# Rest tiles of a cross-attention kernel: context product in two matmul passes, with a doubled numerator tile in the query load's buffer

## The chip, the cores and the metric

One core of one Trainium2 chip runs the whole kernel. The metric is the device time of one execution in microseconds. The kernel before takes 1444.48 us, the median of 3 runs (1444.4 to 1444.61).

## The reference, cut to what matters

A block of three parts on x (8 batches, 64 queries, 512 wide): cross-attention to a context of 1601 rows per batch, causal self-attention, and a feed-forward part with ternary weights. The change lies in the first:

```python
q = rmsnorm((layernorm(x) @ Wq).reshape(B, Sq, H, D), gq)      # B 8, Sq 64, H 16, D 128
k = rmsnorm((ctx @ Wk).reshape(B, Skv, H, D), gk)              # ctx 8 x 1601 x 256
v = (ctx @ Wv).reshape(B, Skv, H, D)
attn = softmax(einsum('bqhd,bkhd->bhqk', q, k) * D ** -0.5)
out = einsum('bhqk,bkhd->bqhd', attn, v).reshape(B, Sq, H * D) @ Wo
```

Wk is folded into the queries and Wv is applied after the sum over keys, so the loop works on context rows of 256 numbers: scores are ctx times folded queries, and the context sum is exp(scores) transposed times ctx. The key norms need ctx @ Wk as well.

## The kernel before, in words

Every fp32 product is made from parts of fp32r: x = x_hi + x_lo, and a product is three matmuls, hi*hi, hi*lo and lo*hi (`products`, L34 to L38). ScalarE makes the hi part by a cast, VectorE the lo part by a subtraction (`low_part`, L41).

The loop has one step for each of 104 key tiles: 8 batches of 13 tiles of 128 context rows. 1601 = 12 x 128 + 64 + 1, so one tile of each batch is its **rest tile**: 64 rows of the batch's own (half "own") and, in the other half ("single"), the last rows of the four batches of the same parity, one of which is the batch's and the others are masked out by `left_mask`. `rest_at` puts the rest tile at place 12 in batches 0, 1, 2, 4 and 6, at place 10 in batches 3 and 5, and at place 5 in batch 7. In batches 3, 5 and 7 its keys are computed together with those of the even batch before, so that step has no key products of its own.

TensorE's step s (loop at L725) multiplies the keys of tile s in four groups g = 0 to 3 (six matmuls each, into two banks in turn), between them the scores of tile s-1 in two halves, and, since numerators lag 14 tiles behind, the context product of one tile u-1 in two halves c2 = 0 and 1, after g = 2 and g = 3. Each half is 2 x 3 matmuls of 128x512 (`weighted_context`, L680).

ScalarE in one step: squares of the key banks with row sums (L1880; L1874 for group 2), the cast of the context tile `high_cT` (L1777), exp of a ring slot (L1900), p_hi (L1907), cn_hi (L1853), k_log and k_rstd, and in some steps work for the ternary weights. VectorE: subtraction of the column maximum (L1271), p_lo, refinement of k_rstd, run_sum (L1305), scaling of the scores (L1239, in rest tiles L1244 with the mask), run_max (L1262), cT_lo, the key sums k_sum (L1196) and k_mean (L1200), and cn_lo. GpSimd makes two all-reduces over partitions at each turn from a batch to the next: the maximum of a batch whose scores are done (L2270), then the sum of the one whose numerators are done (L2277). Then ScalarE takes the logarithm and the exp of the sum (L1923, L1927).

The order on each engine is written out by the loops over s, nothing is scheduled. Waits are semaphores at counts. SyncE issues the loads in such a loop too (loop at L2467): tile loads a step or two ahead, and the folded queries of the next batches in two halves through one buffer, `fq_raw` (L2411): half 1 of batch b+1 at tile 4 of batch b, half 0 of batch b+2 at its tile 7 (`FQ_STEPS` = 4, 7). ScalarE and VectorE split the two halves of batch b+1 in the steps of tiles 4 and 7 of batch b.

## Time and profile before

| | |
|---|---|
| median of 3 runs | 1444.48 us |
| the profiled execution | 1445.53 us |
| its span | 1443.6 us |
| TensorE busy | 1428.5 us, 99%, 6925 matmuls |
| VectorE, ScalarE, GpSimd busy | 1239.7, 992.6, 149.2 us |
| chain that ended last | TensorE 81%, VectorE 14%, issue 3%, ScalarE 2% |

The page gives for each engine its busy time and share of the span. Matmuls are pipelined, and each is recorded as longer (0.39 us) than the distance from its start to the next start, so the distance between starts is what counts. A timeline row has the start in us from the span's start, the duration, engine, line, operation, names out<-in and shape; in brackets stands the idle time of the engine ahead of it and what ended it, where there was any of note. L42 is the line of `low_part`, shared by all lo parts.

### The profile page before, as it was taken

What the parts mean: (1) busy time and instruction counts of PE and PEld (TensorE: products, weight loads), DVE (VectorE), ACT (ScalarE), POOL (GpSimd) and SP (SyncE); (2) the same over time, 40 slices, a digit from 0 to 9 for tenths busy, and PEclk for the clock granted to TensorE, in tenths of its full rate; (3) what the DMA queues carried; (4) which work ended last, traced back from release to release, by engine and by line L of the source; (5) the groups of instructions that cost most, each with busy time, mean ns of one, the idle gap of its engine ahead of it and who ended that gap; (6) DMA issues with size and microseconds to landing.
All of it is one profiled execution on the core that took longest, in us unless ns stands there. A gap on an engine that the chain in (4) does not pass through costs nothing.

```text
span 1443.6 us, 22391 instructions
## 1 busy us (share of the span) xinstructions
PE 1428.5 (99%) x6925; PEld 1176.1 (81%) x6925; DVE 1239.7 (86%) x1997; ACT 992.6 (69%) x3681; POOL 149.2 (10%) x114
## 2 busy tenths in 40 slices
PE   9999999999999999999999999999999999999999
PEld 7778888888888888888888888888887887888887
DVE  8756888999999999999999999998899899877644
ACT  5676777776777678677777776777676666656432
POOL 2210000002000200020002002000200210011342
PEclk9999999999999999999999999999999999999999
DMA  6542332322232233212321331122211034631000
GB/s 204 179 136 85 100 96 63 92 77 73 78 92 78 70 98 93 74 55 84 103 68 58 106 103 52 63 70 59 70 59 45 19 107 145 237 152 70 25 1 30
DMA packets 105622, 125.17 MB, mean 87 GB/s; under 512 B 10912, under 2 KB 80288, under 8 KB 104352
## 3 DMA queue, kind: packets, MB, share of 16 engines
q1 hardware_dynamic: 98208, 116.40, 26.0%
q10 hardware_dynamic: 7296, 7.34, 1.5%
q8 instruction: 56, 0.92, 0.2%
q14 instruction: 62, 0.51, 0.1%
HBM read 101.59 MB, written 22.12 MB: 86 GB/s over the span
## 4 chain that ended last, share of the span: by engine, by line
PE 81%; DVE 14%; issue 3%; ACT 2%; DMA 0%; POOL 0%; DVEq 0%; ACTq 0%
PE ps L36 25%; PE ps L38 24%; PE ps L37 24%; DVE ring L1271 3%; DVE p_lo L42 2%; PE ps L994 2%; PE ps L995 2%; PE ps L1013 1%; PE ps L1014 1%; DVE ring L1239 1%; ACT ps L1880 1%; DVE k_sum L1196 0%; ACT recip L1923 0%; DVE wq_lo L42 0%; DVE q_rstd L1151 0%
## 5 line engine op out<-in xcount | busy, mean ns | idle before, releaser
L1880 ACT ACTIVATE ps<-ps 128x128 f32<-128x128 f32 x1212 | 316.6, 261 | 118.9 <-PE ps L38 117.2
L36 PE MATMUL ps<-wk_hi,cT_hi 128*128 128x512 f32 x808 | 315.8, 391 | 1.4 <-ACT sq L1874 0.5
L38 PE MATMUL ps<-wk_hi,cT_lo 128*128 128x512 f32 x808 | 314.5, 389 | 0.0
L37 PE MATMUL ps<-wk_lo,cT_hi 128*128 128x512 f32 x808 | 314.4, 389 | 0.0
L1880 ACT ACTIVATION_READ_ACCUMULATOR ps<-ps 128x1 f32 x1212 | 224.5, 185 | 0.0
L36 PEld LDWEIGHTS ps<-wk_hi,cT_hi 128*128 128x128 f32 x808 | 151.7, 188 | 37.1 <-issue 3.4
L38 PEld LDWEIGHTS ps<-wk_hi,cT_lo 128*128 128x128 f32 x808 | 151.7, 188 | 31.7
L37 PEld LDWEIGHTS ps<-wk_lo,cT_hi 128*128 128x128 f32 x808 | 151.7, 188 | 31.1
L36 PE MATMUL ps<-fq_hi,cT_hi 128*128 128x512 f32 x416 | 161.9, 389 | 0.0
L38 PE MATMUL ps<-fq_hi,cT_lo 128*128 128x512 f32 x416 | 161.9, 389 | 0.0
L37 PE MATMUL ps<-fq_lo,cT_hi 128*128 128x512 f32 x416 | 161.8, 389 | 0.0
L36 PE MATMUL ps<-p_hi,cn_hi 128*128 128x512 f32 x400 | 156.0, 390 | 0.6 <-DVE p_lo L42 0.6
L37 PE MATMUL ps<-p_lo,cn_hi 128*128 128x512 f32 x400 | 155.7, 389 | 0.0
L38 PE MATMUL ps<-p_hi,cn_lo 128*128 128x512 f32 x400 | 155.6, 389 | 0.0
L1271 DVE TENSOR_TENSOR ring<-ring,col_max 128x1024 f32<-128x1024 f32 x99 | 143.7, 1455 | 1.4 <-POOL col_max L2270 1.4
L1239 DVE TENSOR_TENSOR ring<-ps,k_rstd 128x1024 f32<-128x1024 f32 x96 | 117.3, 1221 | 27.6 <-PE ps L38 25.0
L42 DVE TENSOR_TENSOR p_lo<-ring,p_hi 128x1024 fp32r<-128x1024 f32 x104 | 135.4, 1303 | 0.0
L1900 ACT ACTIVATE ring<-ring 128x1024 f32<-128x1024 f32 x104 | 109.4, 1052 | 37.8 <-DVE ring L1271 37.6
L2270 POOL PARTITION_ALL_REDUCE col_max<-run_max x8 | 26.6, 3322 | 975.5 <-DVE run_max L1262 975.5
L1907 ACT CAST p_hi<-ring 128x1024 fp32r<-128x1024 f32 x104 | 108.5, 1043 | 8.7 <-PE ps L38 8.7
L1262 DVE TENSOR_TENSOR run_max<-run_max,ring 128x1024 f32<-128x1024 f32 x88 | 107.8, 1225 | 3.0
L1305 DVE TENSOR_TENSOR run_sum<-run_sum,ring 128x1024 f32<-128x1024 f32 x83 | 101.3, 1221 | 2.9 <-ACT ring L1900 2.4
(253 smaller groups left out, 2626.9 us busy)
## 6 DMA issues: line engine op xcount, KB each, us to landing
cT_raw<-in_ctxT SPq DMA_DIRECT2D x96, 128.0 KB, 2.7
cn_raw<-in_ctx SPq DMA_DIRECT2D x96, 128.0 KB, 2.3
row_raw<-in_wgu SPq DMA_DIRECT2D x32, 256.0 KB, 2.8
w_raw<-in_wguT SPq DMA_DIRECT2D x32, 256.0 KB, 2.7
qk_scratch<-folded ACTq DMA_DIRECT2D x8, 896.0 KB, 4.2
fq_raw<-qk_scratch SPq DMA_DIRECT2D x14, 512.0 KB, 3.9
pc_scratch<-pc_out SPq DMA_DIRECT2D x7, 1024.0 KB, 4.2
pc_raw<-pc_scratch SPq DMA_DIRECT2D x8, 896.0 KB, 8.4
```

What stands on the lines that cost most here:

```text
L36: pe.matmul(dst, l_hi, r_hi, start=first, stop=False)
L37: pe.matmul(dst, l_hi, r_lo, start=False, stop=False)
L38: return pe.matmul(dst, l_lo, r_hi, start=False, stop=last)
L42: return dve.tensor_tensor(lo, src, hi.bitcast(F32), ALU.subtract)
L994: pe.matmul(bank(bk)[:, toks], wt[:, blk, k, ws], zT_hi[:, k, toks], start=k == 0, stop=False)
L1239: dve.tensor_tensor(dst, raw, rstd, ALU.mult).then_inc(scaled, 1)
L1262: dve.tensor_tensor(run_max[0:n], run_max[0:n], ring_slot(s), ALU.max).then_inc(maxed, 1)
L1271: dve.tensor_tensor(ring_slot(u), ring_slot(u), top_of[0:n], ALU.subtract).then_inc(shifted, 1)
L1305: dve.tensor_tensor(run_sum[0:n], run_sum[0:n], ring_slot(u), ALU.add).then_inc(summed, 1)
L1880: done = act.activation(head, head, ACT.Square, accum_out=k_sum[:, i, g * GH + h:g * GH + h + 1])
L1900: act.activation(ring_slot(u), ring_slot(u), ACT.Exp).then_inc(exped, 1)
L1907: act.copy(numerators(u)[0], ring_slot(u)).then_inc(p_hi_done, 1)
```

## The change

In the rest tiles of batches 0 to 6 (`STACKED`) the 64 rows of the own half leave the other half of the partitions nearly unused. The context product of such a tile is now made of two passes of 128 rows in place of three. The first multiplies the new tile `rest_twice` (the own half's p_hi, in both halves) with `cn_lo`, the second p_lo with `cn_hi`, and the two halves of cn and p hold different parts: cn_lo holds the own half's hi part in one half and its lo part in the other, p_lo holds the own half's lo part, and in the first 32 rows of the single half, through the column of zeros and ones `whole_row`, minus the numerator's hi part, which meets minus the hi and minus the lo part of the context (`turn_sign`, `rest_part`). The single rows stand in that half three times over, with `left_mask` letting through the copies that are needed and `counted` keeping them from being summed twice.

What is new or moved on each engine:
- TensorE: 4 matmuls for each c2 in place of 6, and it waits for `doubled` as well.
- ScalarE: `rest_own` (own half of the ring slot into `rest_twice`) ahead of p_hi, `rest_other` (that half into the other) one step later ahead of cT_hi, and a copy of the own half into cn_lo behind cn_hi.
- VectorE: cn_lo on 64 partitions, then a scalar_tensor_tensor on cn_hi's single half that waits for that copy; p_lo and run_sum of rest tiles as scalar_tensor_tensor.
- GpSimd: memsets of the marker columns and of the mask ahead of the loop; the very last all-reduce also waits for batch 6's rest product.
- SyncE: `rest_twice` lies in the memory of `fq_raw`. So half 0 of the queries of batch b+1 is loaded at tile 3 of batch b, and for b > 1 behind a wait for the rest product of batch b-2.
- Some semaphores of the later self-attention are merged; the order there stays.

```diff
+        rest_twice = nc.alloc_sbuf_tensor_at("rest_twice", [P, HQ], F32R, offset=keys.at)
         fq_raw = keys.take("fq_raw", [P, HQ])
...
+        STACKED = rest_tile[:B - 1]
...
+                if v in STACKED:
+                    pe.wait_ge(doubled, 2 * (b + 1))
+                    for half in range(2):
+                        hh, dst = slice(half * BANK, (half + 1) * BANK), bank(first + c2 * 2 + half)
+                        pe.matmul(dst, c_lo[:, cc], rest_twice[:, hh], start=False, stop=False)
+                        done = pe.matmul(dst, c_hi[:, cc], lo[:, hh], start=False, stop=t == TT - 1)
+                    done.then_inc(av_mm, 1)
+                    return
...
+                if s in STACKED:
+                    b, (parity, own, single) = tiles[s][0], own_rows(s)
+                    low_part(dve, lo[single], cn_raw[own, i % 3], hi[own]).then_inc(rest_split, 1)
+                    dve.wait_ge(rest_split, b + 1)
+                    dve.wait_ge(own_copied, b + 1)
+                    dve.scalar_tensor_tensor(out=hi[single], in0=cn_raw[single, i % 3], scalar=rest_part[single, parity:parity + 1],
+                                             in1=hi[single].bitcast(F32), op0=ALU.mult, op1=ALU.add).then_inc(cn_lo_done, 1)
+                    return
...
+                if u in STACKED:
+                    parity = tiles[u][0] % 2
+                    dve.scalar_tensor_tensor(out=lo, in0=ring_slot(u), scalar=whole_row[:, parity:parity + 1],
+                                             in1=hi.bitcast(F32), op0=ALU.mult, op1=ALU.subtract).then_inc(p_lo_done, 1)
+                    return
...
-                    dve.tensor_tensor(run_sum[0:n], run_sum[0:n], ring_slot(u), ALU.add).then_inc(summed, 1)
+                    if u in rest_tile:
+                        dve.scalar_tensor_tensor(out=run_sum[:], in0=ring_slot(u), scalar=counted[:, b % 2:b % 2 + 1],
+                                                 in1=run_sum[:], op0=ALU.mult, op1=ALU.add).then_inc(summed, 1)
+                    else:
+                        dve.tensor_tensor(run_sum[0:n], run_sum[0:n], ring_slot(u), ALU.add).then_inc(summed, 1)
...
+                if s in STACKED:
+                    (parity, own, single), (hi, lo) = own_rows(s), context_split(s)
+                    act.activation(hi, cn_raw[:, i % 3], ACT.Copy, scale=turn_sign[:, parity:parity + 1]).then_inc(cn_hi_done, 1)
+                    act.copy(lo[own], cn_raw[own, i % 3]).then_inc(own_copied, 1)
+                    return
...
+            def rest_own(u):
+
+                b, (parity, own, single) = tiles[u][0], own_rows(u)
+                act.wait_ge(exped, u + 1)
+                act.wait_ge(fq_lo_done, min(KC * (b + 3), KC * B))
+                act.copy(rest_twice[own], ring_slot(u)[own]).then_inc(doubled, 1)
+
+            def rest_other(u):
+
+                b, (parity, own, single) = tiles[u][0], own_rows(u)
+                act.wait_ge(doubled, 2 * b + 1)
+                act.copy(rest_twice[single], rest_twice[own].bitcast(F32)).then_inc(doubled, 1)
...
                 key_square(s, 1)
+                for u in slots[:1]:
+                    if u - 1 in STACKED:
+                        rest_other(u - 1)
...
                     for u in slots[-1:]:
+                        if u in STACKED:
+                            rest_own(u)
                         numerator_hi(u)
...
+            pool.wait_ge(av_mm, KC * (rest_tile[B - 2] + 1))
             pool.partition_all_reduce(fq_raw[:], run_max[:], P, bass.bass_isa.ReduceOp.max).then_inc(max_spread, 1)
...
-                if tiles[s][1] == FQ_STEPS[1] and tiles[s][0] + 2 < B:
-                    load_fq(tiles[s][0] + 2, 0)
+                if tiles[s][1] == FQ_STEPS[0] - 1 and 0 < tiles[s][0] < B - 1:
+                    if tiles[s][0] > 1:
+                        sp.wait_ge(av_mm, KC * (rest_tile[tiles[s][0] - 2] + 1))
+                    load_fq(tiles[s][0] + 1, 0)
```

VectorE at the turn of batch 2, from the end of the step of tile 0 into that of tile 1; before:

```order
L1196 TENSOR_REDUCE k_sum<-sq 128x4 [waits k_squared]
L1200 TENSOR_SCALAR k_mean<-k_sum 128x16 [waits k_squared,k_summed]
L42 TENSOR_TENSOR cn_lo<-cn_raw,cn_hi 128x256 [waits cn_hi_done]
L42 TENSOR_TENSOR p_lo<-ring,p_hi 128x1024 [waits p_hi_done]
L1271 TENSOR_TENSOR ring<-ring,col_max 128x1024 [waits max_spread]
```

and now:

```order
L1224 TENSOR_REDUCE k_sum<-sq 128x4 [waits k_squared]
L1228 TENSOR_SCALAR k_mean<-k_sum 128x16 [waits k_squared,k_summed]
L42 TENSOR_TENSOR cn_lo<-cn_raw,cn_hi 64x256 [waits cn_hi_done]
L1210 SCALAR_TENSOR_TENSOR cn_hi<-cn_raw,rest_marks,cn_hi 64x256 [waits own_copied,rest_split]
L1322 SCALAR_TENSOR_TENSOR p_lo<-ring,rest_marks,p_hi 128x1024 [waits p_hi_done]
L1299 TENSOR_TENSOR ring<-ring,col_max 128x1024 [waits max_spread]
```

Between k_sum and the subtraction of the column maximum one operation more stands, on cn_hi, behind two waits, and cn_lo has 64 partitions.

ScalarE at the same turn (the L1880 group, now L1922, are the key squares; L1874, now L1916, the square of group 2's bank); before:

```order
L1874 ACTIVATE sq<-ps 128x512
L1907 CAST p_hi<-ring 128x1024
L1880 ACTIVATE ps,k_sum<-ps 128x128 x4
L1853 CAST cn_hi<-cn_raw 128x256
L1888 ACTIVATE k_log<-k_mean 128x16
L1896 ACTIVATE k_rstd<-k_log 128x16
L1880 ACTIVATE ps,k_sum<-ps 128x128 x8
L1777 CAST cT_hi<-cT_raw 128x256
L1900 ACTIVATE ring<-ring 128x1024
L1923 ACTIVATE recip<-col_sum 128x1024
L1927 ACTIVATE recip<-recip 128x1024
L1874 ACTIVATE sq<-ps 128x512
```

and now:

```order
L1916 ACTIVATE sq<-ps 128x512
L1956 CAST rest_twice<-ring 64x1024
L1949 CAST p_hi<-ring 128x1024
L1922 ACTIVATE ps,k_sum<-ps 128x128 x4
L1892 ACTIVATE cn_hi<-cn_raw,rest_marks 128x256
L1893 CAST cn_lo<-cn_raw 64x256
L1930 ACTIVATE k_log<-k_mean 128x16
L1938 ACTIVATE k_rstd<-k_log 128x16
L1922 ACTIVATE ps,k_sum<-ps 128x128 x8
L1962 CAST rest_twice<-rest_twice 64x1024
L1814 CAST cT_hi<-cT_raw 128x256
L1942 ACTIVATE ring<-ring 128x1024
```

Three operations are new: one cast of 64x1024 ahead of p_hi, one of 64x256 behind cn_hi, and one of 64x1024 ahead of cT_hi and the exp.

SyncE in the steps of tiles 2 and 3 of batch 4; before:

```order
L2460 DMA pc_scratch<-pc_out 128x2048
L2395 DMA cT_raw<-in_ctxT 128x2x128
L2407 DMA cn_raw<-in_ctx 128x256
L2416 DMA w_raw<-in_wguT 128x512
L2494 DMA ternary_scratch<-w_out 128x512
```

and now:

```order
L2541 DMA pc_scratch<-pc_out 128x2048
L2476 DMA cT_raw<-in_ctxT 128x2x128
L2488 DMA cn_raw<-in_ctx 128x256
L2492 DMA fq_raw<-qk_scratch 128x1024
L2497 DMA w_raw<-in_wguT 128x512
L2577 DMA ternary_scratch<-w_out 128x512
```

The query load stands between the context tile's load and that of the weight piece. Before, the corresponding one stood in the step of tile 7 of batch 3.

## Rows read from the trace of the kernel before

**Rows 1.** The page, busy us (share of the span) and instructions of each engine.
```profile
PE 1428.5 (99%) x6925; PEld 1176.1 (81%) x6925; DVE 1239.7 (86%) x1997; ACT 992.6 (69%) x3681; POOL 149.2 (10%) x114
```

**Rows 2.** Timeline of TensorE's matmuls: start, us, engine, line, operation, out<-in.
```profile
623.96 0.39 PE L36 MATMUL ps<-p_hi,cn_hi 128*128 128x512 f32 x1
...
625.32 0.39 PE L36 MATMUL ps<-wk_hi,cT_hi 128*128 128x512 f32 x1
```

**Rows 3.** Timeline of TensorE's weight loads, two of seven turns; idle time before.
```profile
628.31 0.19 PEld L36 LDWEIGHTS ps<-wk_hi,cT_hi 128*128 128x128 f32 x1 [0.53 <-issue]
...
770.38 0.19 PEld L36 LDWEIGHTS ps<-wk_hi,cT_hi 128*128 128x128 f32 x1 [0.74 <-issue]
```

**Rows 4.** Timeline of ScalarE at the turn near 618 us.
```profile
616.00 0.26 ACT L1880 ACTIVATE ps<-ps 128x128 f32<-128x128 f32 x1 [1.19 <-PE ps L38]
...
618.05 0.22 ACT L1888 ACTIVATE k_log<-k_mean 128x16 f32<-128x16 f32 x1 [0.54 <-DVE k_mean L1200]
...
622.55 0.40 ACT L1777 CAST cT_hi<-cT_raw 128x256 fp32r<-128x256 f32 x1
624.61 1.06 ACT L1900 ACTIVATE ring<-ring 128x1024 f32<-128x1024 f32 x1 [1.66 <-DVE ring L1271]
...
627.61 0.58 ACT L1874 ACTIVATE sq<-ps 128x512 f32<-128x512 f32 x1
```

**Rows 5.** Timeline of VectorE at the same turn.
```profile
617.31 0.70 DVE L1200 TENSOR_SCALAR k_mean<-k_sum 128x16 f32<-128x16 f32 x1 [1.81 <-ACT ps L1880]
617.54 0.47 DVE L42 TENSOR_TENSOR cn_lo<-cn_raw,cn_hi 128x256 fp32r<-128x256 f32 x1
617.88 1.22 DVE L42 TENSOR_TENSOR p_lo<-ring,p_hi 128x1024 fp32r<-128x1024 f32 x1
619.01 5.56 DVE L1271 TENSOR_TENSOR ring<-ring,col_max 128x1024 f32<-128x1024 f32 x1
```

**Rows 6.** Timeline of GpSimd at the same turn.
```profile
617.89 7.18 POOL L2277 PARTITION_ALL_REDUCE col_sum<-run_sum  x1
```

**Rows 7.** Timelines of VectorE and GpSimd at the turns of batches 0, 1, 6.
```profile
338.71 0.70 DVE L42 TENSOR_TENSOR cn_lo<-cn_raw,cn_hi 128x256 fp32r<-128x256 f32 x1
...
480.34 0.25 DVE L1200 TENSOR_SCALAR k_mean<-k_sum 128x16 f32<-128x16 f32 x1 [0.93 <-ACT ps L1880]
...
481.80 6.30 POOL L2277 PARTITION_ALL_REDUCE col_sum<-run_sum  x1
...
1135.87 5.56 DVE L42 TENSOR_TENSOR p_lo<-ring,p_hi 128x1024 fp32r<-128x1024 f32 x1
```

**Rows 8.** Busy us (xcount) of each engine from 733.25 us, granted clock, DMA share.
```profile
733.25:758.50 25.25, 25.25 (x113) 20.93 (x112) 24.51 (x44) 18.41 (x74) 0.82 (x1) 1.00 0.32 89
```

**Rows 9.** Timelines of VectorE and GpSimd before and at batch 5's turn.
```profile
1022.28 1.23 DVE L1239 TENSOR_TENSOR ring<-ps,k_rstd 128x1024 f32<-128x1024 f32 x1 [0.23 <-PE ps L38]
...
1033.16 1.28 DVE L1244 SCALAR_TENSOR_TENSOR ring<-ps,left_mask,left_rstd 128x1024 f32<-128x1024 f32 x1 [0.26 <-PE ps L38]
...
1038.56 0.60 DVE L1200 TENSOR_SCALAR k_mean<-k_sum 128x16 f32<-128x16 f32 x1 [1.92 <-ACT ps L1880]
...
1039.12 5.60 DVE L42 TENSOR_TENSOR p_lo<-ring,p_hi 128x1024 fp32r<-128x1024 f32 x1
1044.64 1.21 DVE L1271 TENSOR_TENSOR ring<-ring,col_max 128x1024 f32<-128x1024 f32 x1
...
1039.03 6.19 POOL L2277 PARTITION_ALL_REDUCE col_sum<-run_sum  x1
```

**Rows 10.** Groups of VectorE's instructions, 300 to 1100 us: count, busy, mean ns.
```profile
L1317 DVE SCALAR_TENSOR_TENSOR recip<-pc_out,recip 128x1024 f32<-128x1024 f32 x6 | 7.4, 1226 | 0.2
```

**Rows 11.** SyncE and ScalarE around a query load; the page's DMA issues.
```profile
641.77 0.33 SPq L2407 DMA_DIRECT2D cn_raw<-in_ctx  x1
...
656.37 1.06 ACT L1863 CAST fq_hi<-fq_raw 128x1024 fp32r<-128x1024 f32 x1
...
fq_raw<-qk_scratch SPq DMA_DIRECT2D x14, 512.0 KB, 3.9
```

67 lines of the change are left out of this document (49 added, 18 removed).

## The prediction

> **What bounds the kernel now.** I read the page first: of the 1443.6 us span TensorE is busy 1428.5 [rows 1], and the chain that ended last is 81% TensorE (the table above). In the attention loop a 128x512 matmul starts every 0.227 us without a hole (623.96 to 625.32 is six of them) [rows 2], at a granted clock of 1.00 [rows 8]. The change takes four such matmuls from each of seven rest tiles. 28 x 0.227 = 6.35 us is all that it can give, and it is given only where TensorE does not wait afterwards.
>
> So I next looked for the places where TensorE waits in the loop. There are seven, one for each turn from a batch to the next (I name a turn by the batch whose tile 12 has its context product in it: batch 2's is near 618 us): the first key product of the step of tile 2 (I call it K2) loads its weights 0.53 to 0.74 us after the load before it had ended, where one load otherwise follows the next every 0.227 us [rows 3]. At the turn near 628 us that load is at 628.31, and ScalarE's square of the bank it overwrites ran from 627.61 for 0.58, to 628.19 [rows 4]. K2 starts when ScalarE is through, and not when TensorE is: the 18 matmuls from 623.96 on end their row at 623.96 + 18 x 0.227 = 628.04, so TensorE loses some 0.3 us there already.
>
> Then I followed that chain backwards, in the timelines of ScalarE and VectorE. The square is last of a row without a hole: exp of the next batch's first tile at 624.61, logarithm, exp of the sum, square [rows 4]. The exp waits 1.66 us for VectorE's subtraction, which ran from 619.01 for 5.56 us; 1.22 is its normal time (p_lo, equally large) [rows 5]. In those 5.56 us GpSimd's second all-reduce, 617.89 to 625.07, holds VectorE off [rows 6]: 4.34 us. It took hold when VectorE's p_lo was through. And p_lo came after k_mean, which waited 1.81 us for ScalarE, the one that squares TensorE's last key product of the step of tile 0 [rows 5]. So **from the last key product of tile 0 to K2 the time is set by a chain that TensorE only starts**. Whatever TensorE saves in between comes back as waiting.
>
> **Where the saved matmuls lie.** The context product of a rest tile at place 12 (batches 0, 1, 2, 4 and 6) runs in the step of tile 1: for batch 2 between 623.96 and 628.04 [rows 2], behind the start of that chain and ahead of K2. Its 4 x 0.227 = 0.91 us turn into a longer wait at K2. **Five of the seven savings are worth 0.** Batches 3 and 5 have the rest tile at place 10 and its product in the step of tile 12, ahead of the chain. There it depends on VectorE:
> - Batch 3, turn near 758 us: from 733.25 to 758.50 VectorE is busy 24.51 of 25.25 us in 44 operations [rows 8], with no wait on another engine. The all-reduce starts from VectorE's work, and the subtraction hangs on its maximum. Saved TensorE time doesn't reach it: worth 0.
> - Batch 5, turn near 1036 us: VectorE waits for TensorE's scores, 0.23 us at 1022.28 and 0.26 us at 1033.16, and 1.92 us for k_mean [rows 9]. Here the 0.91 us arrive, less what the change adds to VectorE.
>
> **What it adds, to ScalarE.** Rest_own, a 64x1024 cast, goes in ahead of p_hi in the step of tile 0, rest_other ahead of cT_hi in that of tile 1. A cast of 128x1024 takes 1.04 and a 64-partition one has as many elements in each row, so 1.04 each (bounds: 0.4, the 128x256 cast, and 2.1, twice the 1.04). The first has the 1.19 us of idle time in front of the squares at 616.00, the second the 1.66 us in front of the exp at 624.61 [rows 4]: 622.55 + 1.04 + 0.40 = 624.0. The context product, which now waits for the second copy, starts at 623.96 and the copy is through at 623.6. Both cost 0; without the cover the first would cost 1.04 in each turn. The copy of the own half of cn (0.40, as cT_hi) goes into the 0.54 us in which ScalarE sat idle ahead of k_log [rows 4]: 0.
>
> **What it adds, to VectorE.** A new 64x256 scalar_tensor_tensor stands behind cn_lo; the nearest row is the cn_lo itself, 128x256 in 0.42, with a start 0.34 before that of the next. A dependent one also waits about 0.04 to be released, so 0.34 to 0.46; I take 0.4. The tensor_tensor of p_lo and run_sum become scalar_tensor_tensor of the same 128x1024: L1317 is one and takes 1.226 on average, against 1.22 [rows 10]: +0.01 each, counted as 0 (bounds 0 and +0.06, by L1244's 1.28, which reads PSUM [rows 9]).
>
> In the chain at a turn that operation does harm in its place. At 618.01, when cn_lo ends, GpSimd's second all-reduce has been started (617.89) and today p_lo, ready right behind, goes first [rows 5, 6]. The new operation has to wait for a semaphore, in which time GpSimd takes hold; then the new operation, p_lo and the subtraction all stand behind. At the turns of batches 5 and 6 the trace already has GpSimd first: p_lo takes 5.60 and 5.56 us and the subtraction 1.21 [rows 7, 9]. The sum for batch 2, with 0.08 that neighbours overlap: 618.01 + 4.34 + 0.40 + 1.14 + 1.14 = 625.03 for the end of the subtraction, against 619.01 + 5.56 = 624.57, so +0.45. By turn:
> - batch 2 and batch 4 (the same pattern): +0.45 each
> - batch 0: the same, but cn_lo takes 0.70 and not 0.47 [rows 7]; what comes behind its end may be up to 0.23 later: +0.45 to 0.68, taken as +0.5
> - batch 1: k_mean at 480.34 is 1.46 ahead of the all-reduce at 481.80 [rows 7], so the new operation and p_lo still come first: +0.4, plainly added
> - batch 6: GpSimd is first already (p_lo takes 5.56 [rows 7]); one more operation behind it: +0.35
> - batch 3: the operation lies in the stretch in which VectorE has no wait [rows 8], and shifts the all-reduce: +0.45
> - batch 5: +0.4, less the 0.23 of waiting at 1022.28, and the rest goes into the 0.26 at 1033.16. k_mean comes 0.91 earlier, at 1037.65, and p_lo at 1038.21 now beats the all-reduce at 1039.03: it ends at 1039.43, and the subtraction 5.48 later at 1044.91, against 1044.64 + 1.21 = 1045.85 [rows 9]: **-0.95**
>
> Sum: 0.45 x 3 + 0.5 + 0.4 + 0.35 - 0.95 = +1.65 us.
>
> The Trainium skill has a rule for this, in the page "SBUF — State Buffer", section "Who interferes with whom": the second port pair that VectorE and GpSimd share is an exclusive lock, and an operation of VectorE with two inputs in SBUF blocks fully against a GpSimd instruction that reads SBUF, for the whole instruction. That there is a block the trace confirms (5.56 for 1.22 us); that it lasts the whole instruction it does not, as the subtraction ended at 624.57 and the all-reduce at 625.07.
>
> **The moved query load.** The first half of the next queries is loaded at tile 3 of the batch before, and no longer at tile 7 of the one before that. Its waits (the split of the queries before, at tile 7 a batch earlier, and the rest product at tile 1) are met when SyncE gets there. In the step of tile 3 the cn load goes out at 641.77, the query load would follow, about 642.2, and lands 3.9 us later; it is read at 656.37 [rows 11]. That is 10 us of cover: 0. If it were gone, each late microsecond would be one for six batches. SyncE's next load behind it, of a weight piece, waits for ScalarE's work on the piece before in either kernel. GpSimd's new memsets come ahead of its first all-reduce, and it is busy for 149.2 us of the span in all [rows 1]: 0.
>
> **Against which time.** The profiled execution took 1445.53 us, 1.9 more than its span, and 1.05 more than the median 1444.48 of the runs shown. The sum is made in the profiled span and carried over unchanged: 1444.48 + 1.65 = 1446.1. Within 0.2% is 2.9 us here (1441.6 to 1447.4), about what a measurement of this kernel can tell from no change.
>
> **Rivals.**
> - A, *the additions vanish*: the new VectorE operation slips in before the all-reduce, or its 0.4 us is hidden. For it: at batch 1 there is room ahead of GpSimd's start. Against: p_lo and the subtraction follow without idle time either way. Then batch 5 alone counts: 1444.48 - 0.95 = 1443.5.
> - B, *the matmuls are saved after all*: the waits at K2 shrink with TensorE, for instance as GpSimd starts earlier. Between half of it and all: 1444.5 - 3.2 to 6.35, middle 1439.5. Against: in the timeline the exp, and all that comes after, hangs on the subtraction and nothing of TensorE. It needs the step that I read as a chain to be wrong in at least four turns.
> - C, *slower, the hold lasts the whole all-reduce* once VectorE isn't first: 6.19 instead of 4.34 us (GpSimd's at 1039.03 [rows 9]) in the turns of batches 0, 2, 4 and 6, where the new operation comes second: 4 x 1.85 = 7.4 on top, 1453.5. It decides from 0.3 us more per turn on. Against: batch 6 has GpSimd first today and loses only 4.34. The Trainium skill's rule on the shared ports, taken by its word, would make this of it.
> - D, *slower, rest_own doesn't fit* in the 1.19 us ahead of the last squares of tile 0: at twice the time, 2.08 - 0.10 of overlap, it delays k_mean by 0.8 in five turns: 1446.1 + 4.0 = 1450.1. It decides from 1.3 us for the cast. For it: the spare is only 0.15 to 0.25 us. Against: every 1024-element cast of ScalarE takes 1.04.
> That the change doesn't take out what it says I exclude: TensorE's list is 28 matmuls shorter.
>
> **How the numbers follow.** Forecast 0.55: 1446.1, its own range 1444.4 to 1447.8 (additions of 0.3 to 0.7 a turn); 0.47 of it within 0.2%, 0.08 slower. A 0.15, within. B 0.13, faster. C 0.07 and D 0.10, slower. Faster 0.13, same 0.62, slower 0.25. The range takes in A below, and D's milder half above: 1442.8 to 1449.0.
>
> **What would show it.** In the new profile the idle time ahead of K2 should be near 1.3 to 1.8 us at six turns, and 0.1 to 0.4 at that of batch 5, where p_lo should be back at 1.22 us and the subtraction at 5.56. The new 64x256 operation should be the one that takes 4.7 us at the turns of batches 0, 2, 4 and 6. TensorE's busy time should be 6.3 us less. Wrong would be: a wait of TensorE for "doubled" or p_lo that isn't followed by one at K2, K2 waits that stay as they are (B), squares of tile 0 that start late (D), or a hold above 5 us (C).

## The result, and the profile after

The changed kernel took 1451.67 us (median of 5 runs, 1451.41 to 1451.9) against 1444.61 us of the kernel before on the same chip (5 runs): ratio 1.0046, 95% interval 1.0035 to 1.0057. It is 7.1 us slower, where I had forecast 1.65 and a range up to 1449.0. The profiled execution took 1451.9 us with a span of 1449.9, 6.2 us more than before.

The page after, the line of busy times (before: [rows 1]), and from its costliest groups the key product's matmuls (busy, mean ns | idle time before, and what ended most of it):

```profile
PE 1423.5 (98%) x6897; PEld 1171.2 (81%) x6897; DVE 1246.9 (86%) x2004; ACT 1010.3 (70%) x3702; POOL 150.0 (10%) x134
...
L36 PE MATMUL ps<-wk_hi,cT_hi 128*128 128x512 f32 x808 | 315.7, 391 | 9.3 <-ACT sq L1916 9.0
```

TensorE has 28 matmuls fewer and is busy 5.0 us less (6.3 were forecast; the rest went into stretches at half clock, see batch 1's turn), and the kernel is slower: the time went into waits, 9.0 us of them ahead of the key product. The view of TensorE's waits says which (line waited for: us in total, times, longest):

```profile
PE ps L36 <- ACT sq L1916: 9.0, 6, 2.4
...
PE ps L714 <- DVE p_lo L1322: 2.5, 4, 0.8
...
PE ps L714 <- ACT rest_twice L1962: 0.6, 1, 0.6
```

The first line was "0.5, 2, 0.3" in the kernel before. These are the six turns, at K2, as forecast in place: 1.36, 2.41, 1.37, 1.12, 1.37 and 1.38 us in the turns of batches 0, 1, 2, 3, 4 and 6. In four turns (0, 2, 4 and 6) the context product waits as well, for p_lo, 0.39 to 0.84 us.

To see where the time is lost, take the start of every scaling of scores (ring<-ps) in both traces and subtract them pairwise. Between two turns the difference is constant to some 0.04 us, apart from the steps next to a turn or to a rest tile; what it grows by over a turn is what that turn costs. Worked out so for the kernels (us against the profiled kernel before, "start" is the difference ahead of the first turn, "rest" what comes behind the last):

```
                start   b0    b1    b2    b3    b4    b5    b6   rest   span
forecast          0    0.50  0.40  0.45  0.45  0.45 -0.95  0.35   0     1.65
changed         -0.83  1.47  2.39  1.30  0.36  1.21 -0.94  1.02  0.25   6.22
e1_fewer_at12   -0.32 -0.03 -0.01 -0.03  0.03 -0.02 -0.02  0.01 -0.02  -0.39
e2_fewer_at10   -0.41 -0.01 -0.02  0.01 -0.01 -0.01 -0.93 -0.02  0.21  -1.19
e3_no_fixup     -0.94  0.94  0.26  0.70  0.33  0.72 -0.83  0.48  0.14   1.80
e4_load_only    -0.45 -0.03 -0.02 -0.01  0.02 -0.07 -0.02  0.00  0.05  -0.53
e5_plain_plo    -0.67  1.38  1.31  1.16  0.30  1.18 -0.91  0.92  0.07   4.74
e10_plain_cast  -1.39  1.45  2.29  1.30  0.33  1.23 -0.90  0.98  0.11   5.40
e6_cn_early     -0.52  2.35  3.01  2.15  0.35  2.11 -0.93  1.77  0.08  10.37
e8_both          0.17  2.75  3.50  2.50  0.86  2.53 -0.54  2.26  0.11  14.12
e11_cn_behind   -0.78  0.01 -0.08  0.02  0.31  0.01 -0.91  0.64  0.22  -0.56
e12_stack_b5    -1.02 -0.02 -0.02  0.00 -0.02 -0.02 -0.90 -0.04  0.05  -1.98
e13_same_rows    0.07  1.47  2.39  1.26  0.21  1.23 -0.91  1.02  0.09   6.83
```

The column "start" differs by over 1 us between kernels whose code ahead of the first turn is the same, so it is the scatter of the first 100 us and no effect. The columns of the turns repeat to some hundredths. The seven turns of the changed kernel add up to 6.81 us, of the 1.65 forecast. (e14_all_rows is read in its own place below.)

**The turn of batch 2**, VectorE's timeline after (before: [rows 5]):

```profile
620.41 0.77 DVE L1228 TENSOR_SCALAR k_mean<-k_sum 128x16 f32<-128x16 f32 x1 [1.75 <-ACT ps L1922]
621.21 4.74 DVE L42 TENSOR_TENSOR cn_lo<-cn_raw,cn_hi 64x256 fp32r<-64x256 f32 x1
625.98 0.48 DVE L1210 SCALAR_TENSOR_TENSOR cn_hi<-cn_raw,rest_marks,cn_hi 64x256 fp32r<-64x256 f32 x1
626.50 1.28 DVE L1322 SCALAR_TENSOR_TENSOR p_lo<-ring,rest_marks,p_hi 128x1024 fp32r<-128x1024 f32 x1
627.70 1.22 DVE L1299 TENSOR_TENSOR ring<-ring,col_max 128x1024 f32<-128x1024 f32 x1
```

GpSimd's at the same place (before: [rows 6]):

```profile
621.05 6.19 POOL L2357 PARTITION_ALL_REDUCE col_sum<-run_sum  x1
```

ScalarE's (before: [rows 4]), and TensorE's two waits behind it:

```profile
620.21 0.50 ACT L1892 ACTIVATE cn_hi<-cn_raw,rest_marks 128x256 fp32r<-128x256 f32 x1
...
625.77 1.05 ACT L1962 CAST rest_twice<-rest_twice 64x1024 fp32r<-64x1024 f32 x1
...
628.95 1.06 ACT L1942 ACTIVATE ring<-ring 128x1024 f32<-128x1024 f32 x1 [1.70 <-DVE ring L1299]
629.92 1.04 ACT L1978 ACTIVATE recip<-col_sum 128x1024 f32<-128x1024 f32 x1
630.99 1.06 ACT L1982 ACTIVATE recip<-recip 128x1024 f32<-128x1024 f32 x1
631.96 0.58 ACT L1916 ACTIVATE sq<-ps 128x512 f32<-128x512 f32 x1
```

```profile
627.84 0.50 PE L714 MATMUL ps<-rest_twice,cn_lo 128*128 128x512 f32 x1 [0.62 <-DVE p_lo L1322]
...
632.68 0.47 PE L36 MATMUL ps<-wk_hi,cT_hi 128*128 128x512 f32 x1 [1.37 <-ACT sq L1916]
```

The chain is the one of the prediction, link by link, but the operation which takes 4.74 us is cn_lo, the one that I had ahead of the all-reduce. From the all-reduce's start to the end of the subtraction it is now 628.92 - 621.05 = 7.87 us; before it was 624.57 - 617.89 = 6.68. The 1.19 between them is most of the 1.30 us that this turn costs. The rest is that the all-reduce itself starts some 0.13 us later: its two starts are 3.16 us apart, where the kernels were 3.03 apart ahead of the turn.

**The turn of batch 1**, VectorE, GpSimd, ScalarE (before: [rows 7]):

```profile
480.98 0.31 DVE L1228 TENSOR_SCALAR k_mean<-k_sum 128x16 f32<-128x16 f32 x1 [0.88 <-ACT ps L1922]
481.32 0.42 DVE L42 TENSOR_TENSOR cn_lo<-cn_raw,cn_hi 64x256 fp32r<-64x256 f32 x1
481.80 0.48 DVE L1210 SCALAR_TENSOR_TENSOR cn_hi<-cn_raw,rest_marks,cn_hi 64x256 fp32r<-64x256 f32 x1
482.21 1.27 DVE L1322 SCALAR_TENSOR_TENSOR p_lo<-ring,rest_marks,p_hi 128x1024 fp32r<-128x1024 f32 x1
483.40 1.21 DVE L1299 TENSOR_TENSOR ring<-ring,col_max 128x1024 f32<-128x1024 f32 x1
484.54 4.50 DVE L1238 TENSOR_TENSOR k_step<-k_rstd 128x16 f32<-128x16 f32 x1
...
482.49 8.09 POOL L2357 PARTITION_ALL_REDUCE col_sum<-run_sum  x1
...
490.62 1.06 ACT L1978 ACTIVATE recip<-col_sum 128x1024 f32<-128x1024 f32 x1 [1.84 <-POOL col_sum L2357]
...
493.40 0.68 PE L36 MATMUL ps<-wk_hi,cT_hi 128*128 128x512 f32 x1 [2.41 <-ACT sq L1916]
```

Here another thing happens. The all-reduce starts 0.28 us into p_lo, but p_lo and the subtraction behind it both run at full speed; only the 128x16 operation at 484.54 is held. Judged by that row, GpSimd took hold 2.05 us behind its start, where it is 0.16 when nothing large is under way (621.05 and 621.21 above), and it ends at 490.58; ScalarE's logarithm of the sum, which waits for nobody at batch 2's turn, waits 1.84 us for it. And behind TensorE's 2.41 us of idle time its granted clock was down (the view by stretches: length, busy TensorE, weight loads, VectorE, ScalarE, GpSimd, granted clock, DMA):

```profile
493.49:496.90 3.41, 3.41 (x9) 2.64 (x10) 3.31 (x6) 2.74 (x15) 0.00 (x0) 0.50 0.00 0
497.00:500.00 3.00, 3.00 (x15) 2.45 (x14) 3.00 (x4) 2.40 (x12) 0.00 (x0) 1.00 0.16 46
```

Nine matmuls in 3.41 us at 0.50, that is at 1.2 GHz of 2.4, where 15 go into 3.00 us.

**The turn of batch 5**, the one that gains (before: [rows 9]):

```profile
1044.14 1.22 DVE L42 TENSOR_TENSOR p_lo<-ring,p_hi 128x1024 fp32r<-128x1024 f32 x1
1045.27 5.56 DVE L1299 TENSOR_TENSOR ring<-ring,col_max 128x1024 f32<-128x1024 f32 x1
...
1044.94 6.38 POOL L2357 PARTITION_ALL_REDUCE col_sum<-run_sum  x1
```

p_lo is through ahead of the all-reduce, and the subtraction is the one that is held, both as forecast: -0.94 for -0.95.

### The profile page after: what moved, and what is told of

Same layout as the page of the kernel before. It is cut to its first block and busy times, and to the rows that moved or that the text cites. A ratio compares the mean times of both kernels' runs of the same rounds, so it can differ in the third digit from the quotient of the medians.

```text
span 1449.9 us, 22402 instructions
## 1 busy us (share of the span) xinstructions
PE 1423.5 (98%) x6897; PEld 1171.2 (81%) x6897; DVE 1246.9 (86%) x2004; ACT 1010.3 (70%) x3702; POOL 150.0 (10%) x134
## 5 line engine op out<-in xcount | busy, mean ns | idle before, releaser
L1922 ACT ACTIVATE ps<-ps 128x128 f32<-128x128 f32 x1212 | 316.4, 261 | 111.0 <-PE ps L38 109.1
L1922 ACT ACTIVATION_READ_ACCUMULATOR ps<-ps 128x1 f32 x1212 | 224.2, 185 | 0.0
L36 PE MATMUL ps<-p_hi,cn_hi 128*128 128x512 f32 x372 | 145.1, 390 | 0.6 <-DVE p_lo L42 0.6
L37 PE MATMUL ps<-p_lo,cn_hi 128*128 128x512 f32 x372 | 144.8, 389 | 0.0
L38 PE MATMUL ps<-p_hi,cn_lo 128*128 128x512 f32 x372 | 144.7, 389 | 0.0
L1299 DVE TENSOR_TENSOR ring<-ring,col_max 128x1024 f32<-128x1024 f32 x99 | 130.7, 1323 | 1.4 <-POOL col_max L2350 1.4
L42 DVE TENSOR_TENSOR p_lo<-ring,p_hi 128x1024 fp32r<-128x1024 f32 x97 | 118.1, 1219 | 0.0
L1342 DVE TENSOR_TENSOR run_sum<-run_sum,ring 128x1024 f32<-128x1024 f32 x75 | 91.5, 1220 | 2.5 <-ACT ring L1942 2.1
```

Source lines behind the costliest of these rows:

```text
L36: pe.matmul(dst, l_hi, r_hi, start=first, stop=False)
L37: pe.matmul(dst, l_hi, r_lo, start=False, stop=False)
L38: return pe.matmul(dst, l_lo, r_hi, start=False, stop=last)
L42: return dve.tensor_tensor(lo, src, hi.bitcast(F32), ALU.subtract)
L1299: dve.tensor_tensor(ring_slot(u), ring_slot(u), top_of[0:n], ALU.subtract).then_inc(shifted, 1)
L1342: dve.tensor_tensor(run_sum[0:n], run_sum[0:n], ring_slot(u), ALU.add).then_inc(summed, 1)
```

## The experiments

**First group: are the saved matmuls worth anything by themselves?** Both kernels are the kernel before with the third pass left out.

e1_fewer_at12, batches 0, 1, 2, 4 and 6 (e2_fewer_at10 has `(3, 5)` in the same place):

```
+                if v in [rest_tile[k] for k in (0, 1, 2, 4, 6)]:
+                    for half in range(2):
+                        ...
+                        pe.matmul(dst, c_hi[:, cc], hi[:, hh], start=False, stop=False)
+                        done = pe.matmul(dst, c_hi[:, cc], lo[:, hh], start=False, stop=t == TT - 1)
+                    done.then_inc(av_mm, 1)
+                    return
```

> The kernel before, with the third matmul pass (numerator hi times context lo) left out of the context products of the rest tiles at place 12 (batches 0, 1, 2, 4, 6): 20 matmuls of 0.227 us less, 4.5 us, and nothing else changed. Theory (a chain that TensorE only starts sets K2, the first key product of tile 2): no gain, 1444.6 within 0.5, and K2's idle time 0.9 us longer in those five turns. Rival (TensorE's savings count where they are made): 1440.1.

Measured: 1445.51 us, kernel before 1444.75, ratio 1.0005 (0.9996 to 1.0015). In the table no turn moves by more than 0.03 us. TensorE's waits show where the 20 matmuls went:

```profile
PE ps L36 <- ACT sq L1881: 5.8, 7, 1.0
```

From 0.5 us in 2 waits to 5.8 in 7. The five at the shortened products are 1.04 to 1.05 us each, 0.9 more than the 0.14 us at batch 2's turn before (628.34, behind a row that ended at 628.20), which the view doesn't list: **20 matmuls taken out without anything added are worth nothing.**

> The kernel before, with the third pass left out in the rest tiles at place 10 (batches 3 and 5): 8 matmuls, 1.8 us less. Theory: batch 5's 0.9 us arrive, batch 3's do not, as VectorE has no idle time there: 1443.7. Rival (both arrive): 1442.8. Rival (none arrives): 1444.6.

Measured: 1443.93 us, ratio 0.9994 (0.9985 to 1.0004); batch 5's turn -0.93, batch 3's -0.01. By the times alone it is not told from no change; the trace has it to 0.02 us. The half of the prediction that says what is saved stands.

**Second: what of the additions costs?** e3_no_fixup is the changed kernel without the row correction (and with the wait for ScalarE's copy moved to TensorE and SyncE):

```
-                    low_part(dve, lo[single], cn_raw[own, i % 3], hi[own]).then_inc(rest_split, 1)
-                    dve.wait_ge(rest_split, b + 1)
-                    dve.wait_ge(own_copied, b + 1)
-                    dve.scalar_tensor_tensor(out=hi[single], in0=cn_raw[single, i % 3], scalar=rest_part[single, parity:parity + 1],
-                                             in1=hi[single].bitcast(F32), op0=ALU.mult, op1=ALU.add).then_inc(cn_lo_done, 1)
+                    low_part(dve, lo[single], cn_raw[own, i % 3], hi[own]).then_inc(cn_lo_done, 1)
...
```

> The changed kernel without VectorE's 64x256 scalar_tensor_tensor on cn_hi (the context's single half keeps the wrong part). Theory (each VectorE operation between the start of the second all-reduce and the column-max subtraction lengthens the chain by its whole time): 0.48 + 0.04 in six turns, about 3 us less than the changed kernel, 1448.6. Rival (it is hidden behind the all-reduce's hold): 1451.7.

Measured: 1448.03 us, ratio 1.0023 (1.0013 to 1.0032): half of the loss is gone. The turns of batches 0, 2, 4 and 6 cost 0.5 to 0.6 us less, its 0.48 and the 0.03 to 0.04 ahead of it; batch 1's costs 2.1 less, since there the subtraction is held again and the clock stays up:

```profile
481.13 1.28 DVE L1319 SCALAR_TENSOR_TENSOR p_lo<-ring,rest_marks,p_hi 128x1024 fp32r<-128x1024 f32 x1
482.34 5.56 DVE L1296 TENSOR_TENSOR ring<-ring,col_max 128x1024 f32<-128x1024 f32 x1
...
481.86 6.54 POOL L2354 PARTITION_ALL_REDUCE col_sum<-run_sum  x1
```

The 0.5 to 0.9 us left in the turns of batches 0, 2, 4 and 6 are those in which cn_lo takes 4.73 to 4.74 us in this kernel as well. Batch 3's turn hardly moves (0.33 for 0.36): the row correction is not what that turn costs.

e4_load_only, the kernel before with nothing but the load moved:

```
-                if tiles[s][1] == FQ_STEPS[1] and tiles[s][0] + 2 < B:
-                    load_fq(tiles[s][0] + 2, 0)
+                if tiles[s][1] == FQ_STEPS[0] - 1 and 0 < tiles[s][0] < B - 1:
+                    if tiles[s][0] > 1:
+                        sp.wait_ge(av_mm, KC * (rest_tile[tiles[s][0] - 2] + 1))
+                    load_fq(tiles[s][0] + 1, 0)
```

> The kernel before, with the query load alone moved to tile 3 of the batch before. Theory: 10 us of cover, no change, 1444.6. Rival (the moved load or SyncE's order is part of the loss): 0.5 to 3 us slower.

Measured: 1444.65 us, ratio 0.9999 (0.999 to 1.0008), no turn moved by more than 0.07 us. The load costs nothing.

e5_plain_plo makes p_lo with the old tensor_tensor (`if u in STACKED:` in numerator_lo becomes `if False:`):

> The changed kernel with p_lo of the rest tiles made by the plain tensor_tensor again (the single rows' parts are then wrong). Theory: its 1.28 us go back to 1.22, and at batch 1's turn GpSimd gets the port behind p_lo again, as before the change, so that turn loses 1.1 us less and the half-clock stretch after it goes: 1449.2. Rival (who gets the port at batch 1's turn hangs on the time at which the all-reduce starts, not on the kind of operation): 1451.3.

Measured: 1451.58 us, ratio 1.0047 (1.003 to 1.0063). The time did not move, as the rival said. (The profiled execution was the shortest, 1450.42 us against 1451.48 to 1451.93 of the other three; so the table's 4.74 is below what the median shows.) In the turns it is worth 0.09, 0.14, 0.03 and 0.10 in batches 0, 2, 4 and 6, near the 0.06 between 1.28 and 1.22. Batch 1's turn is the useful one. Its timeline and its view by stretches (columns as above; the granted clock is 1.00):

```profile
484.56 4.50 DVE L1238 TENSOR_TENSOR k_step<-k_rstd 128x16 f32<-128x16 f32 x1
...
482.57 8.04 POOL L2357 PARTITION_ALL_REDUCE col_sum<-run_sum  x1
```

```profile
493.00:499.00 6.00, 5.58 (x25) 4.63 (x26) 5.90 (x8) 5.33 (x24) 0.00 (x0) 1.00 0.09 23
```

The 128x16 operation is held as in the changed kernel and TensorE's idle time is 2.35 us, but no stretch at half clock follows, and the turn costs 1.31 in place of 2.39. In e10, e13 and e14 below the handover is as late, the stretch at half clock is there, and the turn costs 2.29 to 2.39. So of batch 1's 2.39 the late handover is about 1.3 and the stretch at half clock about 1.1; and the second does not follow each time from the first. That it is missing here need not come of the plain operation.

e10_plain_cast makes cn_hi with the old cast (`act.activation(hi, ..., scale=turn_sign...)` becomes `act.copy(hi, cn_raw[:, i % 3])`), so that it is through 0.1 us earlier:

> The changed kernel with cn_hi made by the plain cast again, 0.39 and not 0.50 us (the signs of the single rows are then wrong). Theory: cn_lo starts 0.11 earlier and beats the second all-reduce at the turns of batches 0, 2, 4 and 6, so the 4.34 us of hold fall on the operation behind it: about 0.5 us less in each, 1449.5. Rival (cn_lo is held in any case): 0.1 us less in each, 1451.1.

Measured: 1451.52 us, ratio 1.0045 (1.003 to 1.006), no turn moved by more than 0.1: cn_lo is held in it too, 4.73 to 4.74 us in four turns. So it was not ScalarE's cn_hi that let GpSimd get ahead, and my theory of this run fell.

**Third: move the additions out of the way.** e6_cn_early: ScalarE and VectorE split the rest tile's context in the step of tile 0 ahead of the squares and of k_sum (the same calls, further up in both lists).

```
+                for u in last:
+                    if u in EARLY_REST:
+                        low_cn(u)
                 if s in key_of:
                     key_mean(s)
...
```

> The changed kernel with the context tile of the rest tiles at place 12 split earlier: cn_hi and its copy on ScalarE ahead of the square of group 2 (1.21 us idle there), cn_lo and the 64x256 operation on VectorE ahead of k_sum (1.8 us idle there). Everything is computed as in the reference. Theory: those operations leave the chain, the turns of batches 0, 1, 2, 4 and 6 cost at most 0.1 us each, batch 5 gains 0.9, batch 3 loses 0.4: 1444.3. Rival (the loss comes from ScalarE's longer row or the copies of the numerators): stays above 1448.

Measured: 1456.39 us, ratio 1.0081 (1.0066 to 1.0096): 12 us worse than I expected of it, and slower than the changed kernel. VectorE's timeline at batch 2's turn, and ScalarE's:

```profile
619.85 2.00 DVE L42 TENSOR_TENSOR cn_lo<-cn_raw,cn_hi 64x256 fp32r<-64x256 f32 x1
...
623.11 4.33 DVE L1229 TENSOR_SCALAR k_mean<-k_sum 128x16 f32<-128x16 f32 x1
...
627.48 0.22 ACT L1935 ACTIVATE k_log<-k_mean 128x16 f32<-128x16 f32 x1 [5.42 <-DVE k_mean L1229]
```

The first all-reduce (from 619.57) now holds cn_lo for 1.6 us, which pushes k_mean behind the start of the second one (622.80). k_mean is the operation on which ScalarE's whole list hangs, squares and all: ScalarE stood still for 5.42 us. What is held matters as much as for how long.

e8_both: e6 with the square of K2's bank ahead of the logarithm and the exp of the sum on ScalarE.

> As the one before, and at each turn ScalarE squares group 2's bank ahead of the logarithm and exp of the sum, so that K2 (the first key product of tile 2) is released 2.1 us earlier. Everything is computed as in the reference. Theory: K2's wait goes, with the 0.3 us that it costs each turn before the change, and the saved matmuls count: 0.3 x 7 + 0.91 x 5 = 6.6 us less, 1437.7. Rival (the next link of the same chain, VectorE's scaled scores or the evacuation of the sums, then stops TensorE): 1441 to 1444.

Measured: 1459.93 us, ratio 1.0103 (1.0088 to 1.0118). The waits at K2 for the square are gone. In the same view as above, e8:

```profile
PE ps L36 <- ACT ps L1927: 9.0, 7, 2.4
PE ps L36 <- DVE pc_out L1376: 3.4, 7, 0.5
```

and e6:

```profile
PE ps L36 <- ACT ps L1927: 8.5, 5, 2.4
```

The first line, the waits for the key squares that k_mean holds up, e8 has from e6. New is the second: seven waits of 0.2 to 0.5 us for pc_out. It costs 0.35 to 0.5 us more than e6 in every turn, those of batches 3 and 5 included. pc_out needs the sum's reciprocal, and with the square ahead of it that is the chain which ends last. The rival's cause came true, but not its time: both were reckoned from e6's theory, which had failed.

e11_cn_behind: cn_lo and the row correction behind the subtraction, nothing left out.

```
                     if new_max:
                         for v in SUB_IN.get(u, [u]):
                             subtract_max(v)
+                        if u - 1 in STACKED:
+                            low_cn(u - 1)
...
+                    if u in STACKED and tiles[u][1] == TT - 1:
+                        continue
                     low_cn(u)
```

> The changed kernel with one thing moved: in the turns of batches 0, 1, 2, 4 and 6 VectorE makes the low part and the row correction of the rest tile's context (0.42 + 0.48 us) behind the column-max subtraction instead of ahead of the numerators' low part. All work is kept. Theory (VectorE's row of work in the chain is what the change costs): the numerators' low part is now what the column-sum all-reduce holds (5.56 us, as in the turn of batch 6 of the kernel before), the subtraction ends 0.9 us earlier and releases the key product at 631.8 instead of 632.7, but the context product waits until 629.0 instead of 627.8, so TensorE itself comes to the key product at 632.4: 0.3 us gained in each of four turns, and in batch 1's the handover of the port and the stretch at half clock behind it (1.1 + 1.0 us) go: 1448.3 us. Rival 1: the context product's wait is covered and all 0.9 us comes back: 1446. Rival 2: what stands ahead of the hold is not what costs: 1451.6.

Measured: 1445.24 us, ratio 1.0003 (0.9994 to 1.0012). Better than my theory (1448.3) and near rival 1: the turns of batches 0, 1, 2 and 4 cost -0.08 to +0.02 us. VectorE's, GpSimd's and TensorE's timelines at batch 2's turn:

```profile
616.45 0.75 DVE L1228 TENSOR_SCALAR k_mean<-k_sum 128x16 f32<-128x16 f32 x1 [1.76 <-ACT ps L1926]
616.53 1.28 DVE L1322 SCALAR_TENSOR_TENSOR p_lo<-ring,rest_marks,p_hi 128x1024 fp32r<-128x1024 f32 x1
617.73 5.56 DVE L1299 TENSOR_TENSOR ring<-ring,col_max 128x1024 f32<-128x1024 f32 x1
623.32 0.42 DVE L42 TENSOR_TENSOR cn_lo<-cn_raw,cn_hi 64x256 fp32r<-64x256 f32 x1
623.77 0.48 DVE L1210 SCALAR_TENSOR_TENSOR cn_hi<-cn_raw,rest_marks,cn_hi 64x256 fp32r<-64x256 f32 x1
...
617.08 6.70 POOL L2361 PARTITION_ALL_REDUCE col_sum<-run_sum  x1
...
624.36 0.47 PE L714 MATMUL ps<-rest_twice,cn_lo 128*128 128x512 f32 x1 [1.10 <-DVE cn_hi L1210]
```

With cn_lo away p_lo runs beside k_mean and is far enough on when the all-reduce starts. From the all-reduce's start to the end of the subtraction it is 623.29 - 617.08 = 6.21 us, against 7.87. Now the context product waits 1.10 us, which the 0.91 us of matmuls saved in it and the 0.14 us of wait at K2 that is gone make up for: this is what the saved matmuls buy. I had expected p_lo to be the one held, with the subtraction at 1.22 us behind it and its end 0.9 us earlier than in the changed kernel (7.0); that was wrong, by 0.8 us here. Batch 6's turn still costs 0.64; TensorE waits 0.40 us for pc_out behind it.

e12_stack_b5: the changed kernel with `STACKED = [rest_tile[5]]`, the counts of the three semaphores by place in that list, and the values' added rows zero in all other batches.

> The changed kernel with the two stacked passes in batch 5's rest tile alone; the rest tiles of the other batches go in three passes as before (their added rows are zero in the values, and the sums still leave them out by the mark). Theory: only in batch 5's turn does TensorE itself set the time, so the four matmuls saved there are worth 0.92 us, and the turns of batches 0 to 4 and 6 cost nothing but 0.06 us each for the marked sum where it is in the chain: span 1442.8 to 1443.3, time 1444.0 us against 1444.8 of the kernel before, ratio 0.9994. Rival: the cost of the change is spread over what all batches keep (the marked sum, the moved load, two more semaphore waits): then it stays above the kernel before, at 1445 to 1447.

Measured: 1443.84 us against 1444.92, ratio 0.9993 (0.9984 to 1.0002). The trace has 0.04 us or less in every turn and -0.90 in batch 5's, as the theory says. It computes all that the kernel before does, in four matmuls less, and is the fastest of the kernels here that compute everything; the times alone do not quite tell it from no change.

**Fourth: why does GpSimd get ahead of cn_lo?** In the kernel before cn_lo started at 617.54 while k_mean was still running (617.31 to 618.01) [rows 5]. In the changed one it starts at 621.21, 0.03 us behind k_mean's end at 621.18, though its input was there at 620.71; and at 621.05 the all-reduce had started. e13_same_rows tests whether it is that cn_lo reads from one half of the partitions and writes to the other:

```
-                    low_part(dve, lo[single], cn_raw[own, i % 3], hi[own]).then_inc(rest_split, 1)
+                    low_part(dve, lo[single], cn_raw[single, i % 3], hi[single]).then_inc(rest_split, 1)
```

> The changed kernel with the low part of the stacked rest tiles' context read from the same 64 partitions that it is written to, and no longer from the other 64 (so it is not the low part that the product needs; the order, shapes and waits are the same). Theory (the low part that crosses partitions doesn't start while k_mean is still running, as the 128-partition one of the kernel before does, and so GpSimd's all-reduce gets ahead of it): now it starts inside k_mean again, some 0.2 us behind k_mean's start, takes about 0.4 to 0.7 us, and the row correction behind it is what takes 4.8 us; the turns of batches 0, 2, 4 and 6 cost 0.35 to 0.45 us less each: 1449.8 us. Rival 1 (it is the 64-partition shape, or ScalarE's cast and copy, that put it behind): nothing moves, it still takes 4.74 us and starts 0.03 us behind k_mean's end: 1451.6. Rival 2 (the correction too slips in ahead of the all-reduce): about 1446.

Measured: 1451.72 us, ratio 1.0045 (1.0027 to 1.0063); cn_lo takes 4.74 us in four turns as before. As the theory stands, it fell: to read and write the same half was not enough in these turns.

But its trace has more. `single`, the half that is written, is partitions 64 to 127 in the even batches and 0 to 63 in the odd ones. In batch 3, where cn_lo now reads and writes partitions 0 to 63, e13 has

```profile
744.27 0.17 DVE L1228 TENSOR_SCALAR k_mean<-k_sum 128x16 f32<-128x16 f32 x1
744.36 0.41 DVE L42 TENSOR_TENSOR cn_lo<-cn_raw,cn_hi 64x256 fp32r<-64x256 f32 x1
```

so cn_lo starts inside k_mean, and in batch 5 it does too (1024.35, k_mean from 1024.27 to 1024.44). In the changed kernel, where it reads 64 to 127 there and writes 0 to 63, it starts 0.04 us behind k_mean's end in both (743.60 and 743.56; 1023.73 and 1023.69). **An operation of the same shape starts inside the one ahead or behind its end, and what differs is the half that it reads.**

e14_all_rows makes the low part over all 128 partitions, and leaves out ScalarE's copy of the own half and VectorE's wait for it:

```
-                    low_part(dve, lo[single], cn_raw[own, i % 3], hi[own]).then_inc(rest_split, 1)
+                    low_part(dve, lo, cn_raw[0:n, i % 3], hi).then_inc(rest_split, 1)
                     dve.wait_ge(rest_split, b + 1)
-                    dve.wait_ge(own_copied, b + 1)
...
-                    act.copy(lo[own], cn_raw[own, i % 3]).then_inc(own_copied, 1)
```

> The changed kernel with the low part of the stacked rest tiles' context made over all 128 partitions, in the shape 128x256 of the kernel before, and without ScalarE's 64-partition copy of the own half (so the lower half of that operand is not what the product needs). The row correction behind it stays 64x256. The run before this one left the shape at 64 partitions and did not move the hold. Theory (an operation on 64 of the partitions starts only when the one ahead of it on VectorE has ended, where one on all 128 starts as soon as its own input is there, even while k_mean still runs): the low part starts 0.04 us behind the end of ScalarE's cn_hi, inside k_mean, and is through before or as the all-reduce starts; the row correction, itself on 64 partitions, now takes 4.8 us; the turns of batches 0, 2, 4 and 6 cost about 0.4 us less each, the time is 1450.0. Rival (it is ScalarE's cn_hi that comes too late, by its 0.50 us in place of 0.39 and the squares ahead of it): the low part still takes 4.7 us, and the turns cost what they cost in the changed kernel: 1451.6.

Measured: 1450.93 us, ratio 1.0038 (1.0024 to 1.0052). VectorE's timeline at batch 2's turn, and ScalarE's cn_hi:

```profile
619.90 0.77 DVE L1227 TENSOR_SCALAR k_mean<-k_sum 128x16 f32<-128x16 f32 x1 [1.75 <-ACT ps L1920]
620.23 0.44 DVE L42 TENSOR_TENSOR cn_lo<-cn_raw,cn_hi 128x256 fp32r<-128x256 f32 x1
620.72 4.71 DVE L1209 SCALAR_TENSOR_TENSOR cn_hi<-cn_raw,rest_marks,cn_hi 64x256 fp32r<-64x256 f32 x1
...
619.70 0.50 ACT L1891 ACTIVATE cn_hi<-cn_raw,rest_marks 128x256 fp32r<-128x256 f32 x1
```

cn_lo starts 0.03 us behind the end of cn_hi and inside k_mean, and **the row correction is the one held: the picture that the prediction had**. The turns of batches 0, 1 and 2 cost 0.94, 2.39 and 0.78, so 0.5 less in the two where cn_lo had been held. From batch 3 on short stretches of up to 0.4 us come and go in its trace and I don't read single turns; from the end of batch 2's turn to the end of batch 6's 0.3 us come off, less than the 0.8 expected of batches 4 and 6.

So that cn_lo has 64 partitions is not the reason, as the theory of e14 has it: e13's batches 3 and 5 speak against it. What e13, e14 and the changed kernel have in common is the first partition. cn_lo starts inside k_mean, which works from partition 0 on, where it reads and writes from partition 0 on as well, with 64 partitions or with 128; where it reads or writes from partition 64 on, it starts 0.03 to 0.04 us behind the end of what stands ahead. ScalarE's copy, which e14 leaves out, is not it either: in e11 it had ended at 617.04, and cn_lo started at 623.32, 0.03 us behind the subtraction. No run changes the first partition alone in the turns that matter; there it is argued from the other batches.

## Why the prediction was wrong

Step by step, in its own order:

- **TensorE is the engine that is busy, the seven turns are where it waits, and K2 hangs on a chain that it only starts**: right. The chain after is the same, and e1 shows that matmuls in it are worth 0.
- **Five of the seven savings 0, batch 3's 0, batch 5's about 0.9**: right (e1, e2). Batch 5's turn was forecast at -0.95 and measured at -0.94, p_lo and the subtraction in the places given.
- **ScalarE's copies fit**: right. Rest_own took 1.04 us, and the idle time ahead of the squares of tile 0 shrank from 1.19 to 0.24 us (the squares start at 619.10), so none was late for it. Rest_other took 1.05 us and was through at 626.82, ahead of p_lo's end at 627.78. Rival D has nothing in the trace. In batch 3 the context product did wait 0.57 us for rest_other, with no more than 0.36 lost in that turn.
- **The moved load 0**: right (e4).
- **The hold is 4.34 us and not the whole all-reduce**: right. The 64x256 operation takes 0.42 us at batch 1's turn and 4.74 here, 4.32 more, where the all-reduce took 6.19. So rival C fell, which has 1453.5 us and thereby comes nearer to the time than my own number: by luck, as its cause isn't there. The Trainium skill's page "SBUF — State Buffer", section "Who interferes with whom", has the lock kept for the whole instruction; this trace doesn't bear that out.
- **The size of the additions in the chain**: wrong, and this is the step that failed (with batch 1's, below: of the 5.2 us between forecast and measured turns 3.2 are this, and 2.0 are batch 1's). For batch 2 the prediction had the end of the subtraction 7.14 us behind the start of the all-reduce; it was 7.87. The 0.73 are three terms:
  - *"when cn_lo ends, GpSimd's second all-reduce has been started"*: I took cn_lo as done ahead of the hold, from its row in the kernel before. Written to partitions 64 to 127 it doesn't start beside k_mean, falls behind the all-reduce and stands in the hold with its own 0.42 us. It ended 4.90 us behind the all-reduce's start, where the prediction had 0.12 + 4.34 = 4.46: 0.44. e14 shows it (0.5 us in the turns of batches 0 and 2).
  - *The row correction, 0.34 to 0.46, taken as 0.4*: it is 0.48, with 0.03 ahead of it: 0.51, outside my bounds. I had its cost from a row with twice the partitions, less an overlap that it doesn't have. 0.11 more; e3, which leaves it out, gives 0.49 to 0.60 back in these turns.
  - *p_lo as scalar_tensor_tensor at 1.226, bounds 0 and +0.06*: it was 1.28, the upper bound, which I had given to PSUM as its cause. And it doesn't overlap its neighbour: it starts 0.04 us behind the end of the row correction (626.50 and 626.46), where I had 0.08 ahead. In batch 1, where the correction works on partitions 0 to 63, it does overlap (482.21 and 482.28). In all 1.32 for 1.14, 0.18 more; e5 shows 0.03 to 0.14 for the kind of operation.
- **Batch 1, "the new operation and p_lo still come first: +0.4, plainly added"**: the order was right, and the cost 2.39. The subtraction, which I had as the one held, got through as well, and GpSimd was kept waiting, on whose sum ScalarE's list hangs. I had only asked who waits for VectorE when it gives way, and not who waits for GpSimd when VectorE doesn't. About 1.3 us of it are this, and 1.1 the clock (e5 against the changed kernel); the prediction has no term for the clock.
- **Batch 3, +0.45**: 0.36, near in size, but not for the reason given. The all-reduce there starts 0.69 us later than the distance of the two kernels ahead of it (765.93 - 760.91 = 5.02, against 4.33), and 0.35 of it come back by the step of tile 2. Without the row correction (e3) the shift is 0.31, nothing comes back, and the turn costs 0.33. So the operation does shift the all-reduce, and yet taking it out gives 0.03: that the number fits is luck.
- **Range**: the additions were given as 0.3 to 0.7 us a turn, a bound for each turn's scatter. But the terms are the same in each turn, and so was their error: 0.7 to 1.0 us in each of the turns of batches 0, 2, 4 and 6, 3.2 together, and 2.0 in batch 1's.
- **The signs**: not the new 64x256 operation took 4.7 us, but cn_lo; that sign told the failed step at once. The idle time ahead of K2, forecast at 1.3 to 1.8 us in six turns, did not: it is 1.36 to 1.38 in the four turns that cost 0.7 to 1.0 us too much, since the rest of the loss is the context product's own wait for p_lo. And TensorE's busy time fell by 5.0 and not 6.3 us; in e5's trace, which has the full clock up to its last 4 us, it fell by 6.4 (1422.1).

## What to carry to other kernels

An operation that is added in a chain costs its length only if nothing changes hands: look at which engine is holding the other off at that moment, list the operations in a row that could be the one held, and work out the time for each of them, for both engines that wait. Look also at the first partition of each: here an operation on the other half started only when the one ahead had ended, and 0.5 us (620.71 to 621.21) were enough to fall behind the all-reduce. A small operation goes behind the critical one and not ahead of it, even where that makes TensorE wait: e11 has the same work as the changed kernel in another order, and 6 us less. And work that is taken off the busiest engine is worth what e1 says: measure the leaving-out alone, before building what replaces it.
